# Attribute cuts on VectorE and ScalarE, and the merged stage's broadcast loads issued by ScalarE at chunk 12

## The chip, the cores and the metric

One Trainium2 chip, one of its cores. A core has five engines that run their own instruction streams and meet at semaphores: TensorE (PE), VectorE (DVE), ScalarE (ACT), GpSimd (POOL) and SyncE (SP). The metric is the device time of one launch in microseconds, as the median of several runs.

## What is computed

Two graph layers over 3125 nodes of 256 features and 50000 edges, cut to what matters here:

```python
qkv = x @ Wqkv + bqkv                                  # q, k: 16 heads x 8; v: 256
qe = q[src] * SCALE + edge_attr @ Wq_rpe + bq_rpe      # edge_attr: 18 columns
ke = k[dst] + edge_attr @ Wk_rpe + bk_rpe
attn = segment_softmax((qe * ke).sum(-1), src)
x = layernorm(x + segment_sum(v[dst] * attn, src))
red = segment_sum(x[src] + relvectors[type], dst)
x = layernorm(x + gru(red, x))
```

## The kernel before

The edges come sorted by `dst`. The kernel must bring each edge's row (v, k and the attribute terms of its `dst`) to its place in the order by `src`. It works in batches of 16 chunks of 128 edges: NB = 25 batches of edges, J = 416 chunks in all, so 26 rounds of 16. Stages are blocks with a barrier between them.

The **counting stage** (`stage_count` with `project=True`) does three things at once for each of 25 batches. VectorE writes three one-hot tiles (`onehots`: H L358, L L360, D L365). TensorE counts with them (L413, L425, L384) and computes one tile of 128 nodes of `x @ Wqkv` (`products`, L396, L398), whose result ScalarE splits into three bf16 parts in `part` (L451), each after a subtraction on TensorE (`less`, L403). ScalarE's order within batch n is written out: part 0 of tile n-1, part 1 of n-2, part 2 of n-3, then `keep_counts(n)` (L442) and the store of the counts. GpSimd meanwhile cuts the bias and then, in 15 pieces of 96x625 and four instructions each (L501 to L507), the edge attributes into three bf16 parts that SP loads and stores; the buffers are a ring of CB = 4. SP first issues the weights, x and bias, then constants and planes, then this load and store loop.

The **merged stage** (`stage_exchange`) has a loop over chunks. TensorE fetches a chunk's rows by one-hot products (L1155, L1158) into four PSUM buffers, ScalarE evicts them (L1082) into a ring of 16 rows, GpSimd scatters each with an indirect DMA (L1173). Where a row goes is its rank, which is worked out two batches ahead: VectorE's `prepare` (L1186 compares the broadcast low keys, L1194 scans the counts), ScalarE's `place` and `fill`, TensorE's `look` (L1098) at chunk 6, VectorE's `rank` (L1220 to L1231), `compare` (L1202, 16 times) and `rest` (L1209). SP's `store` writes the rank to HBM and waits for its landing; `load_records` then reads 8 records per group of 8 chunks at the data-dependent place, TensorE turns a group (`turn`, L1107) at chunks 8 and 12, and VectorE's `front` (L1247 to L1250) makes the scatter's indices of it. VectorE's order within round n is: `prepare(n+2)`, `rank(n+1)`, `onehots(n+1)` (L1236), `compare(n+2)`, `rest(n+2)`, `front(2n+1)`, `front(2n+2)`; the record group 2n+2 is turned at chunk 8 of round n, and its ranks come from `rank(n+1)`.

All loads of the stage are in SP's queue. In round n it issues `load_counts(n+4)` (L994), `load_batch(n+3)` (low keys L999, whole keys L1002, both broadcast to 128 partitions, 512 KB each), `store(n+1)` (L1019, then the wait), 16 record loads (L1029) and `load_columns(n+2)` (the D keys' broadcast L1008, 512 KB, and three strips of attributes L1012). So what stands between one batch of record loads and the next store is the columns of the round before, the counts and the batch.

Of the kernel before, what the change touches and what calls it, by code (L numbers as in the profile page):

```python
# [6 lines left out]
ALU = mybir.AluOpType  # L7
# [7 lines left out]
P = 128  # L15
# [35 lines left out]
CP, CN, CB = 96, 15, 4  # L51
# [216 lines left out]
def stage_count(nc, s, io, name, flag=None, project=False):  # L268


    with ExitStack() as ctx:
# [7 lines left out]
        if project:  # L279
# [10 lines left out]
            x_in, zeroed, wa_in, kept = sem("x_in"), sem("zeroed"), sem("wa_in"), sem("kept")  # L290
            cuts = [sb(f"cut{a}", [CP, 2, CW], F32) for a in range(CB)]
# [7 lines left out]
        with nc.Block() as block:  # L299
            @block.sync  # L300
            def _(sp):
# [5 lines left out]
                if project:  # L307
                    for a in range(2):
# [4 lines left out]
                        sp.dma_start(xT[:, a, 0:N], io["xT"][a * P:(a + 1) * P, :]).then_inc(x_in, 16)  # L313
                    for into, of in ((slice(0, DIM), slice(2 * DH, 2 * DH + DIM)), (slice(DIM, DIM + DH), slice(DH, 2 * DH)),
                                     (slice(DIM + DH, 512), slice(0, DH))):
                        sp.dma_start(b[:, into], io["bqkv"][:, of].to_broadcast([3, of.stop - of.start])).then_inc(w_in, 16)
# [20 lines left out]
                    for presorted, source in ((s.sorted, io["attrT"]), (s.unsorted, s.attrT)):  # L337
                        with when(sp, presorted):
                            for i in range(CN):
                                if i >= CB:  # L340
                                    sp.wait_ge(cut_lo, i - CB + 1)
                                sp.dma_start(cuts[i % CB][:, 0, :], grid(source)[:, i * CW:(i + 1) * CW]).then_inc(attr_in[i % CB], 16)
# [10 lines left out]
            def _(dve):  # L353
# [13 lines left out]

                with when(dve, flag):
# [12 lines left out]
            def _(pe):  # L381
# [54 lines left out]
            def _(act):  # L436
# [15 lines left out]

                with when(act, flag):
                    if project:
                        act.activation(minus[:, :], s.ident_b[:, :], ACT.Copy, scale=-1.0).then_inc(minus_made, 1)
                    for n in range(NB):
# [8 lines left out]
                        store_counts(n)  # L465
                    if project:
# [10 lines left out]
            def _(pool):  # L477
                if project:
                    pool.wait_ge(w_in, 16 * 9)
                    pool.tensor_scalar(W[:, :, DIM + DH:], W[:, :, DIM + DH:], SCALE, None, ALU.mult).then_inc(w_scaled, 1)  # L480
# [15 lines left out]
                    for i in range(CN):  # L496
                        k = i % CB
                        pool.wait_ge(attr_in[k], 16 * (i // CB + 1))
                        if i >= CB:
                            pool.wait_ge(cut_out[k], 48 * (i // CB))  # L500
# [1753 lines left out]
```

## Time and profile before

| | us |
|---|---|
| median of 3 runs | 2262.2 (2261.32 to 2265.74) |
| the profiled execution | 2263.6 |
| its span, first to last instruction | 2261.9 |
| GpSimd's scatters, merged stage (x416) | 422.4 busy |
| VectorE, whole kernel | 1486.3 busy |
| mean granted TensorE clock | 0.785 |

The page gives each engine's busy time, then groups of instructions with what ended the idle time before them. It is an average over stages with different limits, so the stages are read one by one by the timeline, where a line is: start, duration, engine, line, operation, tiles, and in brackets the idle time before it and what ended that. "SPq" and "ACTq" are DMA issues in the queue of SP or ScalarE.

### The profile page before, as it was taken

Reading aid. Unit: us, or ns where it says so; the run is one execution under the profiler, and the core shown is the slowest. Engines: PE = TensorE matmul, PEld = TensorE weight load, DVE = VectorE, ACT = ScalarE, POOL = GpSimd, SP = SyncE. Lnnn points to the kernel's source line nnn. Section 1 sums busy time; section 2 is a strip of 40 time slices with the busy share of each in tenths; the row PEclk is TensorE's granted clock in tenths of the full one; section 3 lists DMA queues with packets and bytes.
Section 4 is the critical chain, followed back from the end, with each engine's and each line's share of the span. In section 5 each row is a group of like instructions: output and inputs, shape, how many; then the busy total and the mean of one; then the engine's idle time right before and its main releaser. Section 6 shows DMA issues by size and latency. Waiting matters only on the chain. (4 is left out here: it accounts for less than half of the span.)

```text
span 2261.9 us, 38637 instructions
## 1 busy us (share of the span) xinstructions
PE 1444.8 (64%) x6640; PEld 820.5 (36%) x6652; DVE 1486.3 (66%) x4136; ACT 607.7 (27%) x1360; POOL 1172.3 (52%) x1126
## 2 busy tenths in 40 slices
PE   0665355555654573888611688860778888888896
PEld 0222233332332342666501455540333343344453
DVE  3796744443443450999888888898566656565387
ACT  0232344443443451000111466540000000000143
POOL 0894366666666674000000688860777777777100
PEclk9997677877788796555555899985898888788798
DMA  3431576776777653999400677762333333333301
GB/s 100 98 91 50 186 271 242 255 276 245 242 268 255 235 219 130 342 334 329 138 0 0 187 218 217 217 183 71 105 104 104 104 105 105 105 105 103 40 24 34
DMA packets 248368, 363.90 MB, mean 161 GB/s; under 512 B 62359, under 2 KB 192176, under 8 KB 247972
## 3 DMA queue, kind: packets, MB, share of 16 engines
q1 hardware_dynamic: 161428, 175.44, 25.7%
q0 software_dynamic: 53248, 156.99, 20.5%
q10 hardware_dynamic: 33552, 29.84, 4.1%
q8 instruction: 58, 0.95, 0.2%
q14 instruction: 82, 0.67, 0.1%
HBM read 243.85 MB, written 124.89 MB: 163 GB/s over the span
## 5 line engine op out<-in xcount | busy, mean ns | idle before, releaser
L1173 POOL DMA_INDIRECT rows<-exchange_row,exchange_idx x416 | 422.4, 1015 | 230.2 <-ACT exchange_row L1082 142.1
L1864 POOL DMA_INDIRECT neighbours_nbr<-h_rows,neighbours_nb_idx x416 | 395.1, 950 | 186.9 <-issue 66.1
L1668 POOL TENSOR_TENSOR attend_msg<-attend_val,scores_or_h 128x512 f32<-128x512 f32 x208 | 213.3, 1059 | 412.8 <-DMA attend_val<-rows 404.2
L1901 PE MATMUL neighbours_nb_ps<-neighbours_nbr,neighbours_oh 128*128 128x272 f32 x832 | 297.3, 469 | 106.1 <-DMA neighbours_nbr<-h_rows,neighbours_nb_idx 49.8
L1082 ACT ACTIVATE exchange_row<-exchange_psV 128x512 f32<-128x512 f32 x416 | 239.6, 600 | 333.3 <-PE exchange_psV L1158 316.3
L1158 PE MATMUL exchange_psV<-tab,exchange_hot 128*128 x1248 | 313.2, 375 | 0.0
L1961 DVE TENSOR_TENSOR acc<-acc,neighbours_nb_ps 128x272 f32 x416 | 179.3, 431 | 178.2 <-PE neighbours_nb_ps L1901 177.2
L1714 PE MATMUL attend_att_ps<-attend_msg,attend_oh 128*128 128x272 f32 x832 | 220.0, 416 | 44.2 <-DVE acc L1747 26.3
L1901 PEld LDWEIGHTS neighbours_nb_ps<-neighbours_nbr,neighbours_oh 128*128 128x128 f32 x832 | 148.8, 208 | 237.4 <-DVE neighbours_nbr L1947 183.6
L1395 PE MATMUL scores_psQ<-tab,scores_hot 128*128 x1248 | 179.5, 285 | 64.2 <-DVE scores_hot L1405 35.6
L1714 PEld LDWEIGHTS attend_att_ps<-attend_msg,attend_oh 128*128 128x128 f32 x832 | 142.8, 190 | 121.3 <-DVE acc L1747 80.9
L1395 PEld LDWEIGHTS scores_psQ<-tab,scores_hot 128*128 128x128 bf16 x1248 | 129.9, 104 | 113.9 <-issue 76.1
L1247 DVE TENSOR_TENSOR exchange_idx<-exchange_psX,skip 128x8 int32<-128x8 f32 x52 | 8.3, 160 | 245.3 <-PE exchange_psX L1107 242.9
L1158 PEld LDWEIGHTS exchange_psV<-tab,exchange_hot 128*128 x1248 | 137.3, 110 | 78.8 <-issue 31.6
L1747 DVE TENSOR_TENSOR acc<-acc,attend_att_ps 128x272 f32 x416 | 161.0, 426 | 0.9 <-PE attend_att_ps L1714 0.4
L1945 DVE TENSOR_SCALAR neighbours_oh<-iota,relD 128x128 f32<-128x128 f32 x424 | 131.0, 309 | 32.5 <-PE neighbours_nb_ps L1901 18.3
L1155 PE MATMUL exchange_psV<-parts,exchange_A6T 111*128 111x256 bf16 x416 | 129.5, 311 | 30.3 <-ACT exchange_row L1082 20.1
L1107 PE MATMUL exchange_psX<-ident,exchange_rec_in 32*128 32x32 f32 x52 | 14.6, 280 | 181.5 <-DMA exchange_rec_in<-planes 181.4
L1929 ACT ACTIVATE gh<-neighbours_nb_psG 128x512 f32 x26 | 15.5, 597 | 379.1 <-PE neighbours_nb_psG L1888 379.1
L1947 DVE TENSOR_SCALAR neighbours_nbr<-iota,type_of 128x16 f32<-128x16 f32 x424 | 112.3, 265 | 0.0
L1202 DVE SCALAR_TENSOR_TENSOR by_source<-scores_or_h,src_f,before 128x128 f32<-128x128 int16 x400 | 111.0, 346 | 0.0
L1888 PE MATMUL neighbours_nb_psG<-neighbours_wh,neighbours_hT 128*128 128x512 f32 (+1 forms) x208 | 110.1, 663 | 0.0
(331 smaller groups left out, 2180.7 us busy)
## 6 DMA issues: line engine op xcount, KB each, us to landing
attend_val<-rows SPq DMA_DIRECT2D x416, 128.0 KB, 2.3
scores_kq<-rows ACTq DMA_DIRECT2D x208, 128.0 KB, 4.7
scores_kq<-rows SPq DMA_DIRECT2D x208, 128.0 KB, 4.0
scores_hot<-slotT SPq DMA_DIRECT2D x26, 512.0 KB
scores_or_h<-loT SPq DMA_DIRECT2D x25, 512.0 KB
scores_or_h<-keyT SPq DMA_DIRECT2D x25, 512.0 KB, 11.6
exchange_hot<-loD SPq DMA_DIRECT2D x24, 512.0 KB, 4.9
exchange_rec_in<-planes SPq DMA_DIRECT2D x416, 2.0 KB
```

What stands on the lines that cost most here:

```text
L1082: act.activation(row[:, j % RING, :], psV[j % 4][:, :], ACT.Copy).then_inc(evicted, 1)
L1155: pe.matmul(ps[:, DIM:ROW], A6T[:, bass.ds(c, P)], s.parts[0:A6, 0:2 * DH], start=True, stop=False, skip_group_check=True)
L1158: last = pe.matmul(ps[:, 0:DIM + DH], chunk, s.tab[:, bass.ds(t, 1), a, 0:DIM + DH], start=False, stop=(a == 2), skip_group_check=True)
L1173: pool.indirect_dma_start(out=s.rows, out_offset=bass.IndirectOffsetOnAxis(ap=idx[:, j // G % 4, j % G:j % G + 1], axis=0), in_=row[:, j % ...
L1395: last = pe.matmul(psQ[r % 8][:, j % QUAD, :], hot[:, b % 3, j % SPAN * P:(j % SPAN + 1) * P], s.tab[:, bass.ds(t, 1), a, DIM + DH:], star ...
L1668: pool.tensor_tensor(msg[:, half, q:q + 2, 0:DIM].rearrange("p g (h d) -> p g h d", h=H), val[:, group, q:q + 2, :].rearrange("p g (h d) - ...
L1714: pe.matmul(ps[q][:, 0:UW], oh[:, half, q, :], msg[:, half, q, :], start=True, stop=True).then_inc(summed, 1)
L1747: dve.tensor_tensor(acc[:, bass.ds(t, 1), :], acc[:, bass.ds(t, 1), :], ps[q][:, None, 0:UW], ALU.add).then_inc(added, 1)
L1864: pool.indirect_dma_start(out=nbr[half * G + q][:, 0:DIM], out_offset=None, in_=s.h_dram, in_offset=bass.IndirectOffsetOnAxis(ap=idx[:, gr ...
L1901: pe.matmul(ps[q % 4][:, 0:LW], oh[:, half, q, :], nbr[half * G + q][:, :], start=True, stop=True).then_inc(summed, 1)
L1945: dve.tensor_scalar(oh[:, slot, q, :], s.iota[:, :], s.relD[:, bass.ds(n + q, 1)], None, ALU.is_equal).then_inc(oh_made, 1)
L1961: dve.tensor_tensor(s.acc2[:, bass.ds(t, 1), :], s.acc2[:, bass.ds(t, 1), :], ps[q % 4][:, None, 0:LW], ALU.add).then_inc(added, 1)
```

## The change

In the counting stage the attribute cuts move: ScalarE makes the first and second bf16 part of piece i in batches i+2 and i+4, VectorE the two subtractions in batches i+3 and i+5. The ring grows from 4 to 6 buffers, each with one f32 plane instead of two. SP issues the bias first, then the weights, then x in three pieces with a semaphore each; GpSimd cuts the bias before it scales the weights. In the merged stage the load functions take the issuing engine. SP keeps the loads ahead of the loop; in the loop ScalarE issues counts n+4, batch n+3 and columns n+2 at chunk 12 of round n, and SP is left with the rank store and the record loads. VectorE's `onehots(n+1)` moves behind `rest(n+2)`.

```diff
 PW = 2 * DH + 4 * DIM
 UW = DIM + H
 LW = DIM + NREL
-CP, CN, CB = 96, 15, 4
+CP, CN, CB = 96, 15, 6
 CW = RP * E // (CP * CN)
 EPS_SOFTMAX, EPS_NORM = 1e-16, 1e-5
 
...
             dst_hot, dst_counted = sem("dst_hot"), sem("dst_counted")
-            x_in, zeroed, wa_in, kept = sem("x_in"), sem("zeroed"), sem("wa_in"), sem("kept")
-            cuts = [sb(f"cut{a}", [CP, 2, CW], F32) for a in range(CB)]
+            XCUT = [0, 4 * P, 12 * P, N]
+            x_in = [sem(f"x_in{k}") for k in range(len(XCUT) - 1)]
+            zeroed, wa_in, kept, b_in = sem("zeroed"), sem("wa_in"), sem("kept"), sem("b_in")
+            cuts = [sb(f"cut{a}", [CP, CW], F32) for a in range(CB)]
             cut3 = [sb(f"cut3{a}", [CP, 3, CW], BF16) for a in range(CB)]
...
 
                 if project:
+                    for into, of in ((slice(0, DIM), slice(2 * DH, 2 * DH + DIM)), (slice(DIM, DIM + DH), slice(DH, 2 * DH)),
+                                     (slice(DIM + DH, 512), slice(0, DH))):
+                        sp.dma_start(b[:, into], io["bqkv"][:, of].to_broadcast([3, of.stop - of.start])).then_inc(b_in, 16)
                     for a in range(2):
                         w = io["Wqkv"][a * P:(a + 1) * P, :]
                         sp.dma_start(W[:, a, 0:DIM], w[:, 2 * DH:]).then_inc(w_in, 16)
                         sp.dma_start(W[:, a, DIM:DIM + DH], w[:, DH:2 * DH]).then_inc(w_in, 16)
                         sp.dma_start(W[:, a, DIM + DH:], w[:, 0:DH]).then_inc(w_in, 16)
-                        sp.dma_start(xT[:, a, 0:N], io["xT"][a * P:(a + 1) * P, :]).then_inc(x_in, 16)
-                    for into, of in ((slice(0, DIM), slice(2 * DH, 2 * DH + DIM)), (slice(DIM, DIM + DH), slice(DH, 2 * DH)),
-                                     (slice(DIM + DH, 512), slice(0, DH))):
-                        sp.dma_start(b[:, into], io["bqkv"][:, of].to_broadcast([3, of.stop - of.start])).then_inc(w_in, 16)
+                    for k in range(len(XCUT) - 1):
+                        for a in range(2):
+                            sp.dma_start(xT[:, a, XCUT[k]:XCUT[k + 1]], io["xT"][a * P:(a + 1) * P, XCUT[k]:XCUT[k + 1]]).then_inc(x_in[k], 16)
                     sp.wait_ge(zeroed, 2)
                     for c, n in enumerate("kq"):
                         cols = slice(c * DH, (c + 1) * DH)
...
+                def attr_rest(i):
+                    k = i % CB
+                    dve.wait_ge(cut_hi, i + 1)
+                    dve.tensor_tensor(cuts[k][:, :], cuts[k][:, :], cut3[k][:, 0, :], ALU.subtract).then_inc(cut_rest, 1)
+
+                def attr_low(i):
+                    k = i % CB
+                    dve.wait_ge(cut_mid, i + 1)
+                    dve.tensor_tensor(cut3[k][:, 2, :], cuts[k][:, :], cut3[k][:, 1, :], ALU.subtract).then_inc(cut_lo, 1)
...
                     for n in range(NB):
                         onehots(n)
+                        if project and 0 <= n - 3 < CN:
+                            attr_rest(n - 3)
+                        if project and 0 <= n - 5 < CN:
+                            attr_low(n - 5)
...
                     if t == 0:
-                        pe.wait_ge(x_in, 32)
                         pe.wait_ge(zeroed, 1)
                         pe.wait_ge(w_scaled, 1)
                         pe.wait_ge(b_step, 9)
+                    for k in range(len(XCUT) - 1):
+                        if t == XCUT[k] // P:
+                            pe.wait_ge(x_in[k], 32)
...
+                def attr_top(i):
+                    k = i % CB
+                    act.wait_ge(attr_in[k], 16 * (i // CB + 1))
+                    if i >= CB:
+                        act.wait_ge(cut_out[k], 48 * (i // CB))
+                    act.activation(cut3[k][:, 0, :], cuts[k][:, :], ACT.Copy).then_inc(cut_hi, 1)
+
+                def attr_mid(i):
+                    act.wait_ge(cut_rest, i + 1)
+                    act.activation(cut3[i % CB][:, 1, :], cuts[i % CB][:, :], ACT.Copy).then_inc(cut_mid, 1)
...
                         keep_counts(n)
                         store_counts(n)
+                        if project and 0 <= n - 2 < CN:
+                            attr_top(n - 2)
+                        if project and 0 <= n - 4 < CN:
...
                 if project:
-                    pool.wait_ge(w_in, 16 * 9)
-                    pool.tensor_scalar(W[:, :, DIM + DH:], W[:, :, DIM + DH:], SCALE, None, ALU.mult).then_inc(w_scaled, 1)
+                    pool.wait_ge(b_in, 16 * 3)
...
                     pool.tensor_tensor(b3[:, :], b_cut[:, 0, :], b_cut[:, 2, :], ALU.add).then_inc(b_step, 2)
-                    for i in range(CN):
-                        k = i % CB
...
+                    pool.wait_ge(w_in, 16 * 6)
+                    pool.tensor_scalar(W[:, :, DIM + DH:], W[:, :, DIM + DH:], SCALE, None, ALU.mult).then_inc(w_scaled, 1)
...
+        def load_counts(engine, n):
+            if n >= 3:
+                engine.wait_ge(filled, n - 2)
+            engine.dma_start(cnt[:, n % 3, :, :].rearrange("p c h -> p (c h)"), s.counts[n]).then_inc(cnt_in[n % 3], 16)
+
+        def load_batch(engine, n):
+            if n >= 2:
+                engine.wait_ge(looked, n - 1)
+            engine.dma_start(flat(LT[n % 2]), s.loT[None, n * BATCH:(n + 1) * BATCH].to_broadcast([P, BATCH])).then_inc(lob_in[n % 2], 16)
+            if n >= 2:
+                engine.wait_ge(compared, (n - 1) * K)
+            engine.dma_start(flat(keyb[n % 2]), s.keyT[None, n * BATCH:(n + 1) * BATCH].to_broadcast([P, BATCH])).then_inc(key_in[n % 2], 16)
+
+        def load_columns(engine, n):
...
                 for n in range(NG8 // PER):
-                    if n + 4 < NB:
-                        load_counts(n + 4)
-                    if n + 3 < NB:
-                        load_batch(n + 3)
                     if n + 1 < NB:
                         store(n + 1)
                     for g in range((n + 1) * PER, min((n + 2) * PER, NG8)):
                         load_records(g)
-                    if n + 2 < NB:
-                        load_columns(n + 2)
                 sp.wait_ge(slot_made, 1)
                 sp.dma_start(s.slotT.rearrange("(a i e) -> i a e", a=4, e=P), slotT.rearrange("p (a e) -> p a e", a=4)).then_inc(slot_out, 16)
...
+                def ahead(n):
+                    if n + 4 < NB:
+                        load_counts(act, n + 4)
+                    if n + 3 < NB:
+                        load_batch(act, n + 3)
+                    if n + 2 < NB:
+                        load_columns(act, n + 2)
+
                 fill(0)
                 place(0)
                 place(1)
                 for j in range(J):
                     if j % (BATCH // P) == 0 and j // (BATCH // P) + 2 < NB:
                         place(j // (BATCH // P) + 2)
+                    if j % (BATCH // P) == 12:
+                        ahead(j // (BATCH // P))
                     act.wait_ge(fetched, j + 1)
                     slot_free(act, j)
                     act.activation(row[:, j % RING, :], psV[j % 4][:, :], ACT.Copy).then_inc(evicted, 1)
@@ -1314,10 +1342,11 @@
                         prepare(n + 2)
                     if n + 1 < NB:
...
                         prepare(n + 2)
                     if n + 1 < NB:
                         rank(n + 1)
-                        onehots(n + 1)
                     if n + 2 < NB:
                         compare(n + 2)
                         rest(n + 2)
+                    if n + 1 < NB:
+                        onehots(n + 1)
                     for g in range(n * PER + 1, min(n * PER + 3, NG8)):
                         front(g)
```

Left out: the removed GpSimd loop over the pieces, the bodies of the load functions (as before, with `engine` for `sp`) and calls that only gain an argument.

## Rows read from the trace of the kernel before

**Rows 1.** Busy us by stretch: length, PE, PEld, DVE, ACT, POOL, clock, DMA, GB/s.

```profile
70.30:191.20 120.90, 87.62 (x572) 38.18 (x581) 120.87 (x67) 45.76 (x91) 110.55 (x60) 0.92 0.33 92
```

**Rows 2.** Timeline of VectorE (start us, us, what), counting stage, GpSimd cutting.

```profile
156.40 3.45 DVE L360 TENSOR_TENSOR count_src_L<-iota_b,lo_b 128x2048 bf16<-128x2048 bf16 x1
...
167.79 3.45 DVE L360 TENSOR_TENSOR count_src_L<-iota_b,lo_b 128x2048 bf16<-128x2048 bf16 x1
```

**Rows 3.** Timeline of VectorE, end of the counting stage, GpSimd done.

```profile
185.24 2.28 DVE L360 TENSOR_TENSOR count_src_L<-iota_b,lo_b 128x2048 bf16<-128x2048 bf16 x1
...
188.41 2.28 DVE L360 TENSOR_TENSOR count_src_L<-iota_b,lo_b 128x2048 bf16<-128x2048 bf16 x1
```

**Rows 4.** Timeline of the counting stage: first product, first cut, ScalarE's parts.

```profile
65.54 3.75 PE L396 MATMUL count_src_psP<-count_src_Wqkv,scores_or_h 128*128 128x512 f32 x4 [18.47 <-POOL count_src_b L495]
...
70.97 0.96 POOL L501 CAST count_src_cut<-count_src_cut 96x625 bf16<-96x625 f32 x1 [5.58 <-DMA count_src_cut<-in_attrT]
...
76.78 1.57 ACT L451 ACTIVATE tab<-count_src_psP 128x512 bf16<-128x512 f32 x3 [2.12 <-PE count_src_psP L398]
...
80.75 1.57 ACT L451 ACTIVATE tab<-count_src_psP 128x512 bf16<-128x512 f32 x3 [1.99 <-PE count_src_psP L398]
...
190.69 1.57 ACT L451 ACTIVATE tab<-count_src_psP 128x512 bf16<-128x512 f32 x3 [1.97 <-PE count_src_psP L398]
```

**Rows 5.** Timeline of TensorE's weight loads and GpSimd, merged stage.

```profile
269.83 0.14 PEld L1107 LDWEIGHTS exchange_psX<-ident,exchange_rec_in 32*128 32x128 f32 x1 [2.24 <-DMA exchange_rec_in<-planes]
...
297.26 0.98 POOL L1173 DMA_INDIRECT rows<-exchange_row,exchange_idx  x1 [3.70 <-ACT exchange_row L1082]
...
788.05 0.98 POOL L1173 DMA_INDIRECT rows<-exchange_row,exchange_idx  x1 [3.61 <-ACT exchange_row L1082]
...
879.85 0.98 POOL L1173 DMA_INDIRECT rows<-exchange_row,exchange_idx  x1 [0.30 <-issue]
```

**Rows 6.** Timeline of all engines over one loop of the merged stage.

```profile
540.35 0.31 PE L1107 MATMUL exchange_psX<-ident,exchange_rec_in 32*128 32x32 f32 x1 [8.76 <-DMA exchange_rec_in<-planes]
...
540.99 0.74 DVE L1186 TENSOR_SCALAR scores_or_h<-scores_or_h,pcol 128x2048 bf16<-128x2048 bf16 x1
...
543.55 0.35 SPq L1008 DMA_DIRECT2D exchange_hot<-loD  x1
...
545.26 0.18 DVE L1231 TENSOR_TENSOR exchange_rank_of<-exchange_below,exchange_same 128x16 f32<-128x16 f32 x1
...
545.50 0.60 ACT L1082 ACTIVATE exchange_row<-exchange_psV 128x512 f32<-128x512 f32 x1 [0.58 <-PE exchange_psV L1158]
...
546.96 0.51 SPq L1019 DMA_DIRECT2D planes<-exchange_rank_of  x1
...
548.42 0.75 DVE L1236 TENSOR_SCALAR exchange_hot<-exchange_hot,pcol 128x2048 bf16<-128x2048 bf16 x1 [2.99 <-DMA exchange_hot<-loD]
...
560.02 7.75 SPq L1029 DMA_DIRECT2D exchange_rec_in<-planes  x16
...
564.57 0.31 PE L1107 MATMUL exchange_psX<-ident,exchange_rec_in 32*128 32x32 f32 x1 [7.72 <-DMA exchange_rec_in<-planes]
```

**Rows 7.** Timeline of SP, the first batch of the merged stage.

```profile
240.54 0.36 SPq L1019 DMA_DIRECT2D planes<-exchange_rank_of  x1
242.93 0.35 SPq L1029 DMA_DIRECT2D exchange_rec_in<-planes  x1
```

**Rows 8.** Groups of instructions: name, count, busy us, mean ns, idle before.

```profile
L1414 DVE TENSOR_TENSOR scores_qe<-scores_psQ,scores_kq 128x512 f32<-128x512 f32 x104 | 67.9, 681 | 3.8 <-PE scores_psQ L1395 3.6
...
L2113 DVE TENSOR_TENSOR gru_w<-scores_or_h,gru_nn 128x256 f32<-128x256 f32 x25 | 10.4, 417 | 0.0
```

**Rows 9.** The tile of broadcast D keys: its loads, from issue to landing.

```profile
DMA to landing us min/median/max: 4.0/4.8/8.5
```

**Rows 10.** Timeline of VectorE and ScalarE, same loop as rows 6.

```profile
553.46 0.85 DVE L1209 TENSOR_TENSOR exchange_V<-scores_or_h,exchange_V 128x400 bf16<-128x400 f32 x1
...
556.88 0.60 ACT L1082 ACTIVATE exchange_row<-exchange_psV 128x512 f32<-128x512 f32 x1 [0.52 <-PE exchange_psV L1158]
```

More of the change, by code:

```diff
@@ L341, in _ @@
                                     sp.wait_ge(cut_lo, i - CB + 1)
-                                sp.dma_start(cuts[i % CB][:, 0, :], grid(source)[:, i * CW:(i + 1) * CW]).then_inc(attr_in[i % CB], 16)
+                                sp.dma_start(cuts[i % CB][:, :], grid(source)[:, i * CW:(i + 1) * CW]).then_inc(attr_in[i % CB], 16)
                                 if i >= CB - 1:
@@ L465, in _ @@
                         store_counts(n)
+                        if project and 0 <= n - 2 < CN:
+                            attr_top(n - 2)
+                        if project and 0 <= n - 4 < CN:
+                            attr_mid(n - 4)
                     if project:
@@ L984, in stage_exchange @@
         attr_sent = lambda n: 16 * sum(6 if m % 4 == 0 and m else 3 for m in range(n % 4, n + 1, 4))
+        def load_counts(engine, n):
[10 more added lines that the diff above has]
+        def load_columns(engine, n):
+            if n >= 4:
+                done_with(engine, n - 4)
+            to, of = slice(n % 4 * BATCH, n % 4 * BATCH + width(n)), slice(n * BATCH, n * BATCH + width(n))
+            engine.dma_start(hot[:, to], s.loD[None, of].to_broadcast([P, width(n)])).then_inc(lod_in[n % 4], 16)
+            if n == 0:
+                engine.wait_ge(ones_set, 1)
+            for a, b in ((0, 3), (3, 5), (5, 6)):
+                engine.dma_start(A6T[a * RP:b * RP, to], s.attrs3[0:(b - a) * RP, of]).then_inc(attr_in[n % 4], 16)
+                if n % 4 == 0 and n:
+                    engine.dma_start(A6T[a * RP:b * RP, WRAP:], s.attrs3[0:(b - a) * RP, of.start:of.start + P]).then_inc(attr_in[n % 4], 16)
         with nc.Block() as block:
@@ L1029, in load_records @@
                         sp.dma_start(rec[4 * q:4 * q + 4, g % 4, :], s.planes[:, bass.ds(at, P)]).then_inc(rec_in[g % 4], 16)
-                load_counts(0)
-                load_batch(0)
-                load_counts(1)
-                load_batch(1)
-                load_counts(2)
-                load_columns(0)
+                load_counts(sp, 0)
+                load_batch(sp, 0)
+                load_counts(sp, 1)
+                load_batch(sp, 1)
+                load_counts(sp, 2)
+                load_columns(sp, 0)
                 store(0)
@@ L1039, in _ @@
                     load_records(g)
-                load_batch(2)
-                load_counts(3)
-                load_columns(1)
+                load_batch(sp, 2)
+                load_counts(sp, 3)
+                load_columns(sp, 1)
                 for n in range(NG8 // PER):
-                    if n + 4 < NB:
-                        load_counts(n + 4)
-                    if n + 3 < NB:
-                        load_batch(n + 3)
                     if n + 1 < NB:
```

32 lines of the change are left out of this document (removed).

## The prediction

> **What bounds the kernel now.** I read the stretches first, then inside each the timeline of the engine that is busy throughout, then what ended its idle time. Two stretches are touched. From 70.3 to 191.2 us, the counting stage, VectorE is busy for 120.87 of 120.90 us [rows 1]: it is the bound there. In the merged (exchange) stage, 416 chunks from 260 to 881 us, GpSimd's scatters are nearest to the bound: they follow each other with 0.30 us between them, but once per batch of 16 chunks GpSimd stands some 2 to 5 us, waiting for ScalarE's row; first and last of 21 such gaps are shown [rows 5]. In order: VectorE's contents of the first stretch, then the loop that makes those gaps.
>
> In the counting stage an L one-hot (L360) takes 3.45 us while GpSimd cuts the attributes, and the pattern repeats after 11.39 us for two batches, 5.7 us each [rows 2]. Once GpSimd has finished, the same instruction takes 2.28 us and a batch of three one-hots 3.17 us [rows 3]. So GpSimd's work costs VectorE 2.5 us a batch without being on its queue. Under VectorE lies a second limit: TensorE and ScalarE hand the projection back and forth, and ScalarE's three parts start 3.97 us apart when one-hots are in stock [rows 4].
>
> In the merged stage I follow one loop, from one transpose of records to the next: 540.35 to 564.57, 24.2 us [rows 6]. VectorE has the rank at 545.44; SP issues its store only at 546.96, behind seven broadcast and strip loads; SP then waits for the landing until 560.02, 13.06 us; the eight record loads and the transpose take 4.55 us more [rows 6]. With nothing ahead of it the same store lands in 2.39 us (240.54 to 242.93) [rows 7]. The mean loop, from gap to gap, is (788.05 - 297.26) / 20 = 24.54 us; GpSimd alone would need 16 x 1.293 = 20.7 us, with (879.85 - 788.05) / 71 = 1.293 [rows 5]. After 788 no gap is left: the big loads have ended, and that is what an unbound loop looks like.
>
> **Part 1, the attributes leave GpSimd.** Removed: 60 GpSimd instructions, which end nobody's path themselves; VectorE's 2.5 us a batch goes with them. Added to VectorE: two subtractions of 96x625 per cut, 15 cuts. A binary f32 operation takes 417 ns for 256 columns and 681 for 512 [rows 8], so 1.03 ns a column, 0.80 us for 625, less some 0.08 of overlap between neighbours: 0.72. A batch with both is 3.17 + 1.44 = 4.6 us; with one 3.9. Added to ScalarE: two copies of 625 columns; 512 take 0.60 [rows 6], so an estimated 0.7 each. Its batch is then 1.57 (three parts) + 0.5 + 0.35 (issue) + 1.4 = 3.8, just under the 3.97 of the TensorE loop: hidden behind VectorE, and if the copies cost 0.9 each it would still lie under 4.6. From one-hot 3 to 24 there are 21 intervals: 13 at 4.6 and 8 at 3.97 = 92 us.
>
> The start. The bias is loaded first, so the first product need not wait for GpSimd until 65.54 [rows 4]; that alone could bring some 7 us. But ScalarE now takes cut 0 in batch 2, and waits in its queue for that load, behind which its parts, and so TensorE's products, are queued. The load landed at 70.97 [rows 4], and SP has four more x loads to issue ahead of it, some 0.5 us each as the issue rows show [rows 6]: about 72.9. With the copy, 0.7, parts of batch 3 begin at 73.6 and not at 76.78 [rows 4], a gain of 3.2 and not 7. Then 73.6 + 92 = 165.6, where the parts of batch 24 start at 190.69 in the trace [rows 4]. Gain: 25 us. Bounds: 0.65 to 0.85 us per added subtraction, 30 of them, give 28 to 20. The six buffers in place of four and the cut store are covered: store and load have about three batches, 14 us. The rest of the stage and the next two are moved as they are.
>
> **Part 2, the loads leave SP.** SP now issues the rank store as soon as the rank is there and has nothing of its own ahead: 13.06 us become about 2.9 (2.39 plus an estimated 0.5 for traffic of the other queues), and the 1.5 us of issue go too. If nothing replaced this, the loop would be 13 us and GpSimd's 20.7 to 21.1 would bound it. But something does. ScalarE issues the loads of batch n+3 when it reaches chunk 12 of batch n, and VectorE wants that batch's low keys (L1186, prepare) directly after the transpose at **chunk 8** of batch n, ahead of the rank on its queue. In the trace they had been there for long. The new loop, from the transpose on:
> - chunk 11's eviction begins 5.15 us after the transpose and ends at 5.75 (540.35 to 545.50, 0.60) [rows 6]; the count load is issued first, 0.5, so the low keys are issued at 6.25.
> - A broadcast of 512 KB lands 4.87 us after its issue (543.55 to 548.42) [rows 6]; median 4.8, 4.0 to 8.5 [rows 9]. With 0.3 for the count load: 11.4.
> - From L1186 to the rank 4.45 us (540.99 to 545.44) [rows 6]: 15.9.
> - Store 2.9, record loads to the transpose 4.55: **23.4**.
> A second chain runs beside it: after the rank VectorE compares (549.17 to 553.46, 4.3), then L1209, TensorE's look and two chunks (553.46 to 556.88, 3.4) [rows 10]: 15.9 + 7.7 = 23.6, which also ends at the transpose. The loop is **23.6 us** instead of 24.54. ScalarE's own added work, 7 issues of about 0.5, 3.5 us a batch, fits: 9.6 + 1.8 + 3.5 = 15 of 23.6. It also waits, at chunk 0, for the scan of the batch whose keys came late, until about 13.6, so GpSimd's gap moves from chunk 8 to chunk 0 and keeps its size. Moving the D one-hot behind compare and rest costs nothing, since chunk 0 of the next batch wants it 10 us later; its old wait of 2.99 us [rows 6] no longer delays the compare.
>
> The sum: the first transpose, 269.83, waited 2.24 us for records [rows 5]; in the old clock it comes at 267.6. The loop holds for 22 batches (the last low keys are batch 24's), then GpSimd issues 56 chunks without a gap: 3.1 + 55 x 1.293 = 74.2 to the last start. 267.6 + 22 x 23.6 + 74.2 = 861.0 against 879.85 [rows 5]: **-19 us**. Bounds: TensorE at the higher of its two clock levels after the transpose evicts chunk 11 nearly 2 us earlier, which with the landing of 4.0 reaches GpSimd's floor; one microsecond of landing moves the end by 22 us. I take the median row, because it was issued in the same place of the loop, just as the scatters resume.
>
> A page speaks against this part. SP's record loads land in 4.55 us although GpSimd's scatters are in flight [rows 6], so a busy queue does not hold back another one. The Trainium skill, "DMA: Bandwidth & Descriptors", section "Issuing engines are not separate DMA queues", says that loads started by several engines run on the same 16 DMA engines and that several issuers save only issue time; its section "Queues, rings and completion order" says that each DMA engine takes turns between the queues. By the first read strictly, the move would save 1.5 us and not 10 of the store's path, the third rival; by the second, the forecast stands. No row shows a store beside ScalarE's loads.
>
> **The rivals.** (a) The low keys come in time (higher clock, quick landing): GpSimd bounds at 21.1 a batch, 267.6 + 464 + 74 = 806, -74: 2264 - 25 - 74 = 2165. The two chains above speak against it. (b) Slower: the low keys land late. Scatters now run at full pace when they are issued, and the longest landing was 8.5 us [rows 9]; the loop is 27.2, the stage +60, the total 2299. It decides from a loop of 25.6 us, where part 1's gain is used up: a landing of about 7 us. (c) The store still lands after all loads: in the trace 16.5 us after the first of them was issued (543.55 to 560.02) [rows 6]; from 5.75 on, plus 4.55, a loop of 26.8: +51, total 2290. (d) Part 1 gives little, since ScalarE's waits for cuts stall the projection batch after batch: period 5.7 as before, only 3 us left, 2240. ScalarE's 3.8 of 4.6 us speak against it.
>
> **How the numbers follow.** The profiled execution took 2263.6 us with a span of 2261.9; 2263.6 - 25 - 19 = 2219.6. The median of the runs, 2262.2, is 1.4 lower: 2218. Chances: forecast (loop 22.5 to 25) 0.64, (a) 0.14, (b) 0.11, (c) 0.05, (d) 0.06. The likeliest case's own range is 2190 to 2252. To leave out no more than (b), (c) and edges, the low end reaches (a): 2162 to 2252. A measurement of this kernel tells about 0.2% (4.5 us) from no change. Faster by more: the forecast but for its edge, (a) and most of (d), 0.82; slower: (b), (c) and a bit, 0.13; within: 0.05.
>
> **What would show it.** Right: VectorE's L360 at 2.28 us throughout and some 4.6 us a batch; ScalarE's first cut copy waiting for the attribute load; in the merged stage the store landing in about 3 us, VectorE's L1186 waiting for the low keys in every batch, and GpSimd's gap at chunk 0. Wrong: no wait before L1186 and scatters without gaps (a); that wait above 7 us after its issue (b); SP still waiting over 6 us for the rank store (c); VectorE idle in the counting stage (d).

## The result and the profile after

The changed kernel takes 2248.06 us (median of five runs, 2242.35 to 2253.75); the kernel before, run beside it, 2265.74. The ratio is 0.9924 with a 95% interval of 0.9898 to 0.995: some 18 us faster. Faster was forecast, but by 44 us. The profiled execution has a span of 2242.2 us, 19.7 less than before.

**The counting stage** came out as worked out. Its contents from the first cuts to the last parts of the projection loop (columns as in [rows 1]), and single rows of its timeline:

```profile
70.30:165.90 95.60, 78.59 (x550) 33.08 (x548) 88.80 (x94) 63.95 (x117) 0.00 (x0) 1.00 0.42 119
```

```profile
74.82 0.73 ACT L478 ACTIVATE count_src_cut<-count_src_cut 96x625 bf16<-96x625 f32 x1 [3.38 <-DMA count_src_cut<-in_attrT]
75.45 1.54 ACT L471 ACTIVATE tab<-count_src_psP 128x512 bf16<-128x512 f32 x3
...
99.12 2.28 DVE L364 TENSOR_TENSOR count_src_L<-iota_b,lo_b 128x2048 bf16<-128x2048 bf16 x1
103.73 2.28 DVE L364 TENSOR_TENSOR count_src_L<-iota_b,lo_b 128x2048 bf16<-128x2048 bf16 x1
```

GpSimd is idle (0.00), the L one-hot takes 2.28 us throughout where [rows 2] had 3.45, and the pattern repeats after 4.61 us. The last parts of batch 24 start at 165.91, not at 190.69 [rows 4]; the merged stage's first scatter starts at 235.72, not at 260.14: 24.4 us gained. That is a difference of two single traces. In the eleven traces that have this counting stage (after and all runs below but e2 and e10) the first scatter starts between 232.8 and 235.7, after being the latest; in the two that have the old one (before and e2) at 260.1 and 260.7.

**The merged stage** lost 3.6 of them: first to last scatter 235.72 to 859.06, 623.3 us, where before it was 260.14 to 879.85, 619.7. Single traces differ here as well: e1, with the old loop, took 622.5, and e2, with the new one, 628.3. The mean loop, over 21 loops of each timeline, is 24.73 us and was 24.53. The wait of SP's queue moved. Here are the waits of SP's queue over the whole stage (197 to 900 us), first after, then before; the columns are total us, times, longest:

```profile
SPq L1043 <- DVE exchange_rank_of L1259: 267.6, 24, 13.8
SPq L1048 <- DMA planes<-exchange_rank_of: 88.6, 25, 5.5
```

```profile
SPq L1024 <- DMA planes<-exchange_rank_of: 246.3, 25, 12.7
```

SP no longer waits 9.9 us for a store to land but 3.5; instead it waits for the rank. The rank is late because of the low keys. One loop of the timeline of after, from transpose to transpose (the one of before is in [rows 6]):

```profile
344.92 0.31 PE L1135 MATMUL exchange_psX<-ident,exchange_rec_in 32*128 32x32 f32 x1 [2.32 <-DMA exchange_rec_in<-planes]
...
349.52 0.46 ACTq L1018 DMA_DIRECT2D scores_or_h<-loT  x1
...
355.28 0.75 DVE L1214 TENSOR_SCALAR scores_or_h<-scores_or_h,pcol 128x2048 bf16<-128x2048 bf16 x1 [9.62 <-DMA scores_or_h<-loT]
...
359.56 0.17 DVE L1259 TENSOR_TENSOR exchange_rank_of<-exchange_below,exchange_same 128x16 f32<-128x16 f32 x1
359.76 0.38 SPq L1043 DMA_DIRECT2D planes<-exchange_rank_of  x1
...
364.80 5.29 SPq L1053 DMA_DIRECT2D exchange_rec_in<-planes  x10
365.11 0.83 PE L1126 MATMUL exchange_psR<-exchange_V,scores_or_h 128*128 128x50 bf16 x16 [3.80 <-DVE exchange_V L1237]
...
369.21 0.24 PE L1135 MATMUL exchange_psX<-ident,exchange_rec_in 32*128 32x32 f32 x1 [0.93 <-DMA exchange_rec_in<-planes]
```

ScalarE issues the low keys 4.60 us after the transpose, VectorE has stood 9.62 us when they land 5.76 later, the rank follows after 4.48, the store needs 5.04 until SP issues the first record load, the records 4.41 more. Those five are 24.3 us. Means over 21 loops, us, for the forecast, after, and the runs of the next section ("store" is from its issue to the first record load):

```
                        transpose    to the    to the   store  records to   loop
                        to low-key   one-hot   rank            transpose
                        issue
forecast                  6.25        5.15      4.45     2.9      4.55      23.4
after (chunk 12)          4.55        5.60      4.49     5.25     4.82      24.73
e11 chunk 10              2.62        5.56      4.48     5.34     4.85      22.88
e8 chunk 8               -2.22        6.13      4.49     5.86     6.75      21.03
e3 chunk 4               -5.65        8.72      4.47     4.74     8.41      20.72
e4 low keys at chunk 4   -7.33        8.05      4.48     8.12     7.39      20.73
e5 others at chunk 4      4.35        4.92      4.49     8.25     5.20      27.24
e12 the same, in halves   4.32        5.08      4.48     7.38     5.59      26.88
e9 scatters halved        3.79        5.13      4.46     3.94     4.95      22.30
e6 store in two           4.86        5.40      4.47     5.46     4.90      25.11
```

The table is worked out from the start times of the timeline's rows (the rank counts from its end, and the store's issue follows it by 0.03 us in all of them). A low-key issue with a minus sign goes out ahead of the transpose. In the first two batches of after, which have no scatters or loads of ScalarE beside them, the store takes the 2.3 to 2.4 us of the kernel before:

```profile
234.69 0.36 SPq L1043 DMA_DIRECT2D planes<-exchange_rank_of  x1
237.01 0.74 SPq L1053 DMA_DIRECT2D exchange_rec_in<-planes  x2
```

### The profile page after: what moved, and what is told of

It reads as the page before. It is cut to its first block and busy times, and to the rows that moved or that the text cites. A ratio compares the mean times of both kernels' runs of the same rounds, so it can differ in the third digit from the quotient of the medians.

```text
span 2242.2 us, 38654 instructions
## 1 busy us (share of the span) xinstructions
PE 1476.1 (66%) x6652; PEld 831.0 (37%) x6652; DVE 1460.6 (65%) x4166; ACT 617.7 (28%) x1390; POOL 1067.1 (48%) x1066
## 5 line engine op out<-in xcount | busy, mean ns | idle before, releaser
L1186 PE MATMUL exchange_psV<-tab,exchange_hot 128*128 x1248 | 332.5, 393 | 0.0
L1110 ACT ACTIVATE exchange_row<-exchange_psV 128x512 f32<-128x512 f32 x416 | 228.6, 599 | 304.4 <-PE exchange_psV L1186 252.4
L1990 DVE TENSOR_TENSOR acc<-acc,neighbours_nb_ps 128x272 f32 x416 | 179.8, 432 | 180.7 <-PE neighbours_nb_ps L1930 180.1
L1214 DVE TENSOR_SCALAR scores_or_h<-scores_or_h,pcol 128x2048 bf16<-128x2048 bf16 x25 | 21.9, 875 | 215.6 <-DMA scores_or_h<-loT 215.6
L1917 PE MATMUL neighbours_nb_psG<-neighbours_wh,neighbours_hT 128*128 128x512 f32 (+1 forms) x208 | 116.1, 694 | 0.0
L1759 DVE TENSOR_SCALAR attend_oh<-iota,by_source 128x128 f32<-128x128 f32 x212 | 93.3, 441 | 25.5 <-PE attend_att_ps L1743 25.4
```

The lines of the kernel that those rows point to most:

```text
L1110: act.activation(row[:, j % RING, :], psV[j % 4][:, :], ACT.Copy).then_inc(evicted, 1)
L1186: last = pe.matmul(ps[:, 0:DIM + DH], chunk, s.tab[:, bass.ds(t, 1), a, 0:DIM + DH], start=False, stop=(a == 2), skip_group_check=True)
L1990: dve.tensor_tensor(s.acc2[:, bass.ds(t, 1), :], s.acc2[:, bass.ds(t, 1), :], ps[q % 4][:, None, 0:LW], ALU.add).then_inc(added, 1)
```

## The experiments

Theory A: the loop is the chain of the five terms; whatever takes the low keys out of it leaves GpSimd as the bound. Its rival B: ScalarE's pause for seven issues and the traffic of the loads bound the loop, wherever they lie.

### The two parts, each alone

e1 is before with the diff's hunks of the counting stage, e2 before with those of the merged stage.

> Only the counting stage is changed; the merged stage is as before. The traces of before and after put the last part of the projection loop at 190.69 and 165.91 and the first scatter at 260.14 and 235.72, so if the two parts are independent this kernel is 24 to 25 us faster than before (ratio 0.989), with 24.5 us per loop in the merged stage. Rival: the counting stage's gain is bought with something later (the stages behind it start in another state, for instance of the clock), and less than 20 us stay.

Measured: 2241.97 us beside 2267.0, ratio 0.9892 (0.9871 to 0.9913): 25 us faster. First scatter at 234.66, loop 24.63. That is what was expected, and the rival, a gain taken back later, is out.

> Only the merged stage is changed. The trace of after takes from first to last scatter 623.3 us, that of before 619.7, so if the parts are independent this kernel is 3 to 6 us slower than before (ratio 1.002). Rival (the forecast on record, with the miss coming from an interplay with the counting stage): some 19 us faster.

Measured: 2270.84 beside 2267.0, ratio 1.0019 (1.0006 to 1.0033): 4 us slower. First to last scatter 628.3 us. That is within what was expected, 3 to 6 us slower, and the two parts add up (25 faster and 4 slower, against 18 faster for both): the merged part by itself is a small loss. All of the gain is the counting stage's.

### Where in the batch the loads are issued

```
-                    if j % (BATCH // P) == 12:
+                    if j % (BATCH // P) == 4:      # e3; 8 in e8, 10 in e11
                         ahead(j // (BATCH // P))
```

> All of after, but ScalarE issues the loads at chunk 4 of each batch and not at chunk 12. Theory A: the loop of 24.7 us is the chain low keys issued 4.6 after the transpose + landing 5.6 + 4.5 to the rank + store 5.3 + records to the transpose 4.8. Issued eight chunks earlier the first two terms are covered, the chain is at most 0.6 + 4.5 + 5.3 + 4.8 = 15.2, and GpSimd bounds at 20.7 to 21.3 us a loop: 22 x 3.5 = 77 us faster than after, about 2165 to 2175. Rival B: what bounds is ScalarE's pause of 4.5 us for its seven issues together with the traffic of the 16 DMA engines, wherever in the batch it lies: the loop stays at 24 to 25 and the time within 10 us of after.

Measured: 2176.37 beside 2267.0, ratio 0.9604 (0.9585 to 0.9624); loop 20.72. The waits between 270 and 700 us, of after first, then of e3:

```profile
SPq L1048 <- DMA planes<-exchange_rank_of: 66.3, 17, 5.5
DVE scores_or_h L1214 <- DMA scores_or_h<-loT: 161.4, 17, 11.0
POOL rows L1201 <- ACT exchange_row L1110: 89.9, 85, 4.2
```

```profile
SPq L1048 <- DMA planes<-exchange_rank_of: 69.2, 21, 4.6
DVE scores_or_h L1214 <- DMA scores_or_h<-loT: 2.4, 1, 2.4
POOL rows L1201 <- ACT exchange_row L1110: 26.2, 86, 0.3
ACT exchange_row L1110 <- DMA rows<-exchange_row,exchange_idx: 179.8, 51, 8.9
```

VectorE's wait for low keys falls from 161.4 us to 2.4, GpSimd's longest wait for a row from 4.2 us to 0.3, and ScalarE now waits 179.8 us for scatters to free its 16 rows: the signature of a stage that GpSimd bounds. ScalarE still issues the same seven loads, so rival B is out.

In e4 only the counts and the low keys go at chunk 4:

```
+                    if j % (BATCH // P) == 4:
+                        ahead_low(j // (BATCH // P))     # load_counts(n + 4), low keys of n + 3
                     if j % (BATCH // P) == 12:
-                        ahead(j // (BATCH // P))
+                        ahead_rest(j // (BATCH // P))    # compare keys of n + 3, load_columns(n + 2)
```

> All of after, but the counts and the low keys alone are issued at chunk 4; the compare keys, the D keys and the attribute strips stay at chunk 12. Theory A (low keys' lateness sets the loop, the other loads do not): VectorE's wait before the low-key one-hot is gone; the rank comes 5 us after the transpose, the store is then issued together with the other loads of ScalarE and may land in 5 to 8 us, the compare keys land 10 to 11 us after the transpose, compare 4.3 and look and two chunks 3.4 behind them only for the next look: loop 21 to 22, some 60 to 77 us faster than after. Rival B (the other broadcast loads and their issue time bound): within 10 us of after, with the store landing in 10 us or more.

Measured: 2174.24, ratio 0.96 (0.9581 to 0.9619), loop 20.73, the store landing in 8.12 us. The low keys alone are the late load (the small counts went with them, but it is for the low keys that VectorE waits, 161.4 us in after and 2.0 here in the same stretch), and once GpSimd bounds, even a store of 8 us is covered.

> All of after, with ScalarE's loads at chunk 8. Theory A: what counts is the transpose, which TensorE has in its queue ahead of chunk 8. ScalarE issues behind the eviction of chunk 7, that is before the transpose wherever TensorE waits for records, so the low keys do not depend on the transpose and the chain is broken: 20.7 to 21.5 us a loop, within 15 us of the run with chunk 4 (2176), and not half way between it and after. Rival B (each chunk earlier brings its 1.2 us): 4 chunks bring 22 x 4.6 = 100 us at most, but GpSimd's bound stops it at the same 2176, or, if ScalarE comes to chunk 8 only about when the transpose comes, some 22 x 2.5 = 55 us are gained: 2193.

Measured: 2174.44 beside 2267.88, ratio 0.9591 (0.9577 to 0.9605). The loop is 21.03, as theory A had it. The low keys go out 2.2 us ahead of the transpose on the mean (8.1 ahead to 0.5 behind), 0.7 us in the loop shown, and VectorE waits 66.1 us for them between 270 and 700 us, against 161.4 in after:

```profile
390.93 0.44 ACTq L1018 DMA_DIRECT2D scores_or_h<-loT  x1
...
391.62 0.22 PE L1135 MATMUL exchange_psX<-ident,exchange_rec_in 32*128 32x32 f32 x1 [1.11 <-issue]
...
395.62 0.96 DVE L1214 TENSOR_SCALAR scores_or_h<-scores_or_h,pcol 128x2048 bf16<-128x2048 bf16 x1 [3.36 <-DMA scores_or_h<-loT]
```

> All of after, with ScalarE's loads at chunk 10, two chunks behind the transpose and not four. Theory A (chain from the transpose through the low keys): in the trace of after chunks 10 and 11 are evicted within about 1.2 us, so the low keys are issued 3.2 to 3.8 us after the transpose and not 4.6; the loop is 23.7 to 24, 15 to 25 us faster than after (about 2225 to 2233). Rival (the gain of 70 us with chunk 8 comes bit by bit with each chunk, 18 us for each): 35 us faster, about 2213. A jump lies then between chunk 10 and chunk 8, where the load leaves the chain.

Measured: 2212.72 beside 2265.63, ratio 0.9762 (0.9749 to 0.9775): 35 us faster than after, the rival's number. The mechanism is the chain's all the same: the low keys went out 2.62 us after the transpose (2.0 to 3.2), 1.93 earlier than in after, and the loop is 1.85 shorter. I had read the place of chunk 10 off one loop, in which chunks 10 and 11 were evicted close together. No jump shows between 10 and 8 either: another 1.85 us of loop are gained, and then GpSimd's 20.7 are nearly reached (21.03). So the runs fit one microsecond of loop for each microsecond of issue, down to that bound.

### What delays the rank store

It lands in 2.4 us alone and in 5.25 in after. In e5 the low keys stay at chunk 12, and the other loads go at chunk 4 of the batch behind (`ahead_rest(j // (BATCH // P) - 1)`).

> The opposite of the run before it: the counts and the low keys stay at chunk 12, the compare keys, D keys and strips are issued at chunk 4 of the batch that follows. Theory A (only the lateness of the low keys sets the loop): low keys still issued 4.5 us after the transpose and landing in 5 to 5.6 us, store 5, records 4.8: loop 24.0 to 24.7, 0 to 15 us faster than after. Rival B (ScalarE's pause of 4.5 us right behind chunk 12 costs as well, since it stops the evictions that GpSimd waits for): 20 us or more faster than after. Either way the store lands as slowly as in after, about 5 us, since none of its 5.25 us there lay beside ScalarE's loads.

Measured: 2298.3 beside 2267.88, ratio 1.0138 (1.0121 to 1.0155), 50 us slower than after. Neither number came, and the miss taught most. Rows of its timeline:

```profile
419.63 0.33 ACTq L1023 DMA_DIRECT2D scores_or_h<-keyT  x1
419.99 0.45 ACTq L1033 DMA_DIRECT2D exchange_hot<-loD  x1
...
421.36 0.38 SPq L1049 DMA_DIRECT2D planes<-exchange_rank_of  x1
...
430.74 6.41 SPq L1059 DMA_DIRECT2D exchange_rec_in<-planes  x13
```

ScalarE stands at chunk 0 for VectorE's scan, which also comes behind the late low keys. From 419.2 to 422.8 it works through what is stored up, and its queue issues the loads meanwhile, from 419.6 on, just as the rank is made. The store lands 9.38 us after its issue, 8.25 on the mean. That is 3.0 us more than in after, where most of ScalarE's loads are through by then. The loop is 2.5 us longer, 55 us over 22 loops, for the 50 that were measured. The compare keys also come late here, but in 19 of 21 loops it is still the records that the transpose waits for. So a store beside ScalarE's loads does pay. What of the 5.25?

> All of after, but GpSimd's scatters carry only the first 256 of the 512 columns of a row (the K and Q columns are left out, so the scores that are computed later are not the reference's): the same 416 scatters and descriptors, 1 KB and not 2 KB a row. Theory S (what delays the rank store from 2.4 to 5.25 us, and a part of the low keys' landing, is the scatters' traffic on the 16 DMA engines): store 3.5 to 4.2 us, low keys 4.9 to 5.2, loop 22.5 to 23.5 and the merged stage 30 to 50 us shorter than the 623 us of after. Rival (it is the number of transfers under way, or ScalarE's loads): store and loop as in after. Only the merged stage is to be compared, since the later stages read rows of half the length.

Measured: 2192.14 beside 2265.63; in the merged stage, first to last scatter 571.4 us instead of 623.3, store 3.94, loop 22.30. One loop's store:

```profile
411.91 0.38 SPq L1043 DMA_DIRECT2D planes<-exchange_rank_of  x1
415.85 6.26 SPq L1053 DMA_DIRECT2D exchange_rec_in<-planes  x12
```

The store's surcharge over 2.4 us falls from 2.85 to 1.5 with half the scatter bytes (their packets in the trace are of 4 KB in both runs, half as many here), so traffic of the scatters delays it. It is not theirs alone, since the rest of ScalarE's loads beside the store halved too. The trace's DMA packets, worked out for the 21 loops of the table, show both. The store's 128 packets of 64 bytes start within 0.2 us of each other in the first two batches and within 2.3 us on the mean (0.7 to 3.5) in later ones. In the 3 us behind a store's issue 0.7 to 1.1 MB of scatters and 0 to 0.24 MB of ScalarE's loads start. The store's time goes with the second number more closely than with the first (correlation 0.86 against 0.56): the seven loops with the least of ScalarE's loads, 0.08 MB on the mean, take 4.5 us, the seven with the most, 0.22 MB, 6.2. In the one loop of after with none it is 3.62:

```profile
608.17 0.38 SPq L1043 DMA_DIRECT2D planes<-exchange_rank_of  x1
611.79 7.67 SPq L1053 DMA_DIRECT2D exchange_rec_in<-planes  x16
```

So the expectation of e5, that none of the 5.25 us lay beside ScalarE's loads, does not hold. By that one loop some 1.2 us of the 2.85 are the scatters' and 1.6 go with the last of the loads; how they share it was not tested by a run. In e5 the 3.0 us more are nearly all spent ahead of the store's first packet, which starts 3.9 us behind the issue and not 1.3, while the spread grows only from 2.3 to 2.6.

Is it a turn for each packet? e6 doubles them:

```
+                    for c in (slice(0, K // 2), slice(K // 2, K)):
-                        ... rank_of[0:rows, n % 2, :]).then_inc(stored[n % 2], 16)
+                        ... rank_of[0:rows, n % 2, c]).then_inc(stored[n % 2], 16)
```

> All of after, but the rank store goes as two DMAs of 8 columns each: 256 packets of 32 bytes and not 128 of 64, the same bytes. Theory T (each small packet of the store takes its turn with a 4 KB packet of GpSimd's scatters, 8 packets on each of 16 DMA engines in 2.2 us in the trace of after where they take 0.2 us without traffic): spread 4.4 us and 0.5 us for the second issue, landing 7.9 and not 5.25, loop 27.4, 50 to 60 us slower than after, about 2300 to 2310. Rival U (the store waits once for traffic of the other queues, whatever its packets): 0.5 us a loop, 11 us slower, about 2260.

Measured: 2258.85 beside 2267.88, ratio 0.9963 (0.995 to 0.9976), 11 us slower than after, which is rival U's number; the store 5.46, its 256 packets of 32 bytes again within 2.3 us on the mean. Theory T is out: the surcharge does not grow with the store's packets. e12 halves the other side's instead: keys and D keys of e5 as two DMAs of half the columns each.

> The run with the compare keys, D keys and strips at chunk 4 (2298 us, rank store beside ScalarE's loads, landing 8.25 us on the mean), but the compare keys and the D keys go as two DMAs of half the columns each: 256 packets of 2 KB and not 128 of 4 KB, the same bytes. What the runs show of the store so far: 2.4 us alone, 3.9 beside scatters of half the bytes, 5.25 beside the full scatters, 8.25 beside those and ScalarE's loads, and no change when the store itself has twice as many packets. Theory P (it waits for a turn of the other queue, a fixed number of packets, so that the bytes of a packet set the length of the turn): the loads' share of 3.0 us is halved, landing 6.7 to 7.2, loop 1 to 1.5 us shorter, 20 to 30 us faster than 2298, less up to 10 us for ScalarE's two further issues. Rival Q (it waits for bytes: a backlog of the DMA engines that is worked off whatever the packets): landing 8.0 to 8.8, and the time 2298 to 2315.

Measured: 2292.4 beside 2264.48, ratio 1.0127 (1.0102 to 1.0151); store 7.38, between the two theories' ranges and with a time that cannot be told from e5's. Whether the store waits for a turn or for a backlog of bytes stays open. The strips still had 4 KB packets, so neither is excluded.

The Trainium skill, "DMA: Bandwidth & Descriptors", section "Issuing engines are not separate DMA queues", lets several issuers save issue time only. The runs lie between that and a separate road. The store took 12.63 us behind the loads in one queue, 8.25 beside them in another, 5.25 when they were nearly through. The section "Queues, rings and completion order" has each DMA engine drain a whole packet of some 9 to 17 descriptors from one row before it takes the next. Its packet is a group of descriptors; what is called a packet of the store above is one record of the trace. A turn by such groups would agree with e6, since the store's 8 or 16 descriptors an engine would both be about one; no run here shows the groups.

### Two small steps

> All of after, but VectorE's D one-hot stands behind the rank again, ahead of compare and rest. In the trace of after the second chain (rank, compare, rest, look, two chunks) ends about 1 us before the records come. Theory A: the first chain sets the loop, the one-hot's 0.75 us are mostly covered: 0 to 6 us slower than after. Rival B: the second chain is the longer one in most batches, or VectorE waits for the D keys (issued 1 us behind the low keys, 9 us to land) ahead of the compare: 15 us or more slower.

```
                         rank(n + 1)
+                        onehots(n + 1)
                     if n + 2 < NB:
                         compare(n + 2)
                         rest(n + 2)
-                    if n + 1 < NB:
-                        onehots(n + 1)
```

Measured: 2238.83 beside 2267.88, ratio 0.9885 (0.9866 to 0.9905), not slower than after; the intervals overlap. In all 21 loops of after, and in 19 of 21 here, the transpose waits for the records. The second chain does not bound, and the one-hot's place is worth nothing that can be seen.

> The version with the low keys at chunk 4 (2174), and in the counting stage each of the four steps of a cut (two of ScalarE, two of VectorE) one batch later, so that ScalarE's parts of batch 3 are not queued behind the wait for the first cut's load (3.38 us in the trace of after, copy at 74.82). Theory A (that wait stands in the loop of the projection): first part of batch 3 at about 71 and not 75.45, the stage and all behind it 3 to 4.5 us earlier, 2170. Rival B (VectorE's own work sets the end, since the same 30 subtractions remain and it was busy throughout from 79 us on): within 1.5 us of 2174.

Edit, on e4: `attr_top(n - 3)`, `attr_mid(n - 5)` on ScalarE, `attr_rest(n - 4)`, `attr_low(n - 6)` on VectorE. Measured: 2171.38 beside 2265.63, ratio 0.9585 (0.957 to 0.96). Against e4 the parts of batch 3 start 0.3 us earlier (72.57 against 72.91) and those of batch 24 1.1 us (162.29 against 163.39):

```profile
72.57 1.57 ACT L471 ACTIVATE tab<-count_src_psP 128x512 bf16<-128x512 f32 x3 [2.12 <-PE count_src_psP L418]
74.95 0.73 ACT L478 ACTIVATE count_src_cut<-count_src_cut 96x625 bf16<-96x625 f32 x1 [0.40 <-ACT cnt L462]
```

The wait for the load is gone, but it was worth little. The 3.38 us and the copy at 74.82 that the expectation started from are those of one trace, the latest of eleven: in the others the first copy starts between 71.85 and 73.83, and in e4 at 72.28, after a wait of 2.31. The total cannot be told from e4's. e3, e4, e8 and e10 all beat both kernels, by some 90 us against before.

## Why the prediction was right and wrong

**The bound before and part 1: right.** 25 us were forecast, 24.4 are in the trace, 25 in e1. The batch is 4.61 us against 4.6 worked out, a subtraction 0.80. The first cut landed 1.9 us later than forecast in this trace (74.82 against 72.9; the median of the eleven traces with this stage is 73.1), and the last parts still came at 165.91 against 165.6.

**Part 2: the chain was right, a term was mis-sized.** What was forecast to stand in the loop stands in it, in that order: the low keys behind chunk 11, VectorE's wait in every batch, SP's shorter wait. The failed step is "Store 2.9", the 2.39 us of an idle machine "plus an estimated 0.5 for traffic of the other queues": it measured 5.25. Over 22 loops that is 52 us. In its place the runs show a store that pays for what is in flight beside it: 3.94 with half the scatter bytes, 8.25 with ScalarE's loads issued at the same moment. The 0.5 had been taken from the record loads, which land quickly although scatters are in flight, and a 2 KB load of 4 packets is not a store of 128. The row that was nearest, [rows 7], was one without traffic.

Other terms moved the other way. The low keys went out 4.55 us after the transpose, not 6.25, since TensorE's clock changes: 3.18 us where the four chunks ran at the full clock (transpose 369.21, issue 372.39), 5.51 at half (418.17, 423.68). I had taken the value of one loop with the clock at 0.55 from 540 to 546 us, and named the other level only as a bound. Contents of those two stretches, clock in the third number from the end:

```profile
369.20:374.00 4.80, 2.75 (x17) 1.66 (x17) 0.38 (x4) 2.39 (x4) 3.22 (x4) 1.00 0.55 192
...
418.00:423.00 5.00, 4.83 (x17) 2.38 (x17) 0.39 (x4) 2.08 (x4) 3.78 (x5) 0.50 0.55 206
```

That gave back 1.7 us a loop, by luck and not by the forecast's reasoning; without it the loop would have been 26.4 and the kernel slower than before. Landing and records cost 0.45 and 0.27 more. Sum: -1.7 + 0.45 + 0.04 + 2.35 + 0.27 = +1.4 on the chain's 23.35, and 24.7 is what was measured. The frame held to the microsecond: first transpose at 243.18, 24.4 earlier than the 267.6 worked out in the old clock, 22 loops to 784.88, the last start 74.2 after that, as forecast. Only the loop, 24.62 over those 22 and not 23.6, is off: 22 x 1.02 = 22.4 us, against 22.5 missing at the last scatter. The profiled execution, 2244.04, misses its 2219.6 by 24.4. The median misses 2218 by 30, since it lies 4 us above the profiled execution, where the forecast put it 1.4 below.

**The second chain** (23.6 forecast, and taken as the bound) ended ahead of the first one. In the loop shown the look starts at 365.11, 20.2 us after the transpose, and two chunks and 0.93 us of idle time later the records come. e7 lengthened that chain at no cost. So the forecast named the wrong one of its two chains as the bound; they were 0.25 us apart in it.

**Why the stage got longer at almost the same loop** was in the forecast's own count of 22 loops: before, the last low keys were issued a loop further ahead, so there 21 loops were full and the next took 17.65 us. Distance of the load is worth about 7 us at the end.

**The rivals.** (b) had the right direction, low keys decide, with landings of 5.6 and not 8.5. (c), a store behind all loads, came true in part: the store takes 5.25 us and not 2.9, but for the scatters and the last of the loads together, and not behind all of them. (a), GpSimd's bound at 2165, is what e3, e4 and e8 come near (2174 to 2176): it needed an issue that does not stand behind the transpose, and not a quicker landing. (d) did not occur.

## What to carry to other kernels

A load that an in-order engine issues behind a data-dependent instruction inherits that instruction's lateness. Moving loads off a queue is half the job; the other half is to ask what the new issuer has waited for at that point, and to put the issue ahead of the loop's closing dependence (here four chunks earlier, worth 70 us, where the move itself cost 4). Take the landing of a small transfer from a row with the traffic that it will have, not from an idle one, and of a term that has two values by the clock use the mean of both over many loops.

## What the hardware showed

The same 8 KB store of 128 packets needed, from its issue to the next DMA's issue, 2.4 us alone, 3.9 beside scatters of 1 KB rows, 5.25 beside scatters of 2 KB rows (both with the last of ScalarE's loads, 0.08 and 0.15 MB on the mean), 8.25 with three queues busy and 12.63 behind 1.5 MB in its own queue. Twice as many packets in the store changed that by 0.2 us. I had not expected the store to pay so much where all queues together keep the 16 DMA engines busy only 68% of the time over the merged stage:

```profile
235.60:860.20 624.60, 379.32 (x2098) 207.55 (x2096) 273.58 (x1241) 261.69 (x458) 421.06 (x416) 0.78 0.68 242
```
